# Attention and ternary FFN layer: maxima of later weights taken and sent a quarter chunk later, second group of FFN pieces a slot later, x's first tiles loaded in two pieces

## What was changed

The write of the maxima (values_out) moves from behind the third low transpose to between the fourth high and the fourth low transpose of chunks 0 and 2; their reload (values_in) moves from behind the fourth low transpose to behind the first low transpose of the next chunk. VectorE takes the maxima (w_maximum) in slot 3, ahead of the row scales, and no longer at the end of slot 2. FFN pieces 3 to 5 are issued at the end of chunk 2, not of chunk 1, and thus behind that chunk's load of weights. The first four tiles of x come in two DMAs with a semaphore each, and the first maxima of the weights are taken behind the aggregation of these tiles' statistics.

```diff
--- before.py
+++ after.py
@@ -158,7 +158,7 @@
         u_ps = [pb("u_ps0"), pb("u_ps1")]
 
 
-        x_in = [sem("x_in0"), sem("x_in1"), sem("x_in2")]
+        x_in = [sem(f"x_in{j}") for j in range(4)]
         ident_zero, ident_set = sem("ident_zero"), sem("ident_set")
         cst_set = sem("cst_set")
 
@@ -408,6 +408,12 @@
                             sp.wait_ge(pv_hi, pvs)
                         sp.wait_ge(p_hi, tiles)
                         turn_high((r + 1) % 2, i)
+                        if i == 3 and maxima:
+                            sp.wait_ge(ident_set, 1)
+                            sp.wait_ge(w_max, n + 2)
+                            if pre and r == 2:
+                                sp.wait_ge(sum_in, 16)
+                            values_out(rows_of(z, 2), both(W_MAX, z), max_out[z])
                         sp.wait_ge(ident_set, 1)
                         if not (first and r == 0):
                             sp.wait_ge(pv_done, pvs)
@@ -416,18 +422,12 @@
                         if r == BODY - 1 and i >= 1:
                             for c, tile in norm_tiles(it, norms)[i - 1:i]:
                                 turn_rows(it, c, tile)
-                        if i == 2 and maxima:
-                            sp.wait_ge(ident_set, 1)
-                            sp.wait_ge(w_max, n + 2)
-                            if pre and r == 2:
-                                sp.wait_ge(sum_in, 16)
-                            values_out(rows_of(z, 2), both(W_MAX, z), max_out[z])
-                        if i == 3 and maxima:
+                        if i == 0 and r % 2 == 1:
                             sp.wait_ge(ident_set, 1)
                             sp.wait_ge(max_out[z], 16 * turn)
                             values_in(rows_of(z, 2), 2, max_in[z])
-                        if first and r < 2 and i == CT - 1:
-                            for j in range(3 * r, 3 * r + 3):
+                        if first and r % 2 == 0 and i == CT - 1:
+                            for j in range(3 * (r // 2), 3 * (r // 2) + 3):
                                 ffn_half(j)
                         if i == 0 and pre and r == 0:
                             sp.wait_ge(sum_out, 16)
@@ -837,13 +837,15 @@
                 nc.scalar.activation(wo_hl[:, par, HI, :], wo_raw[:, par, :], ACT.Copy,
                                      scale=col(W_MUL + 2 * par + 1)).then_inc(wo_high, 1)
 
-            act.dma_start(acc_t[:, 0:CT, :], x_v[:, 0:CT, :]).then_inc(x_in[0], 16)
+            for j in range(2):
+                t = slice(CT // 2 * j, CT // 2 * (j + 1))
+                act.dma_start(acc_t[:, t, :], x_v[:, t, :]).then_inc(x_in[j], 16)
             act.wait_ge(cst_set, 1)
             nc.scalar.copy(cst[:, 62:63], cst[:, 63:64]).then_inc(table_set, 1)
             act.wait_ge(table_set, 1)
-            act.dma_start(acc_t[:, CT:AHEAD, :], x_v[:, CT:AHEAD, :]).then_inc(x_in[1], 16)
-            act.wait_ge(x_in[1], 16)
-            act.dma_start(acc_t[:, AHEAD:TILES, :], x_v[:, AHEAD:TILES, :]).then_inc(x_in[2], 16)
+            act.dma_start(acc_t[:, CT:AHEAD, :], x_v[:, CT:AHEAD, :]).then_inc(x_in[2], 16)
+            act.wait_ge(x_in[2], 16)
+            act.dma_start(acc_t[:, AHEAD:TILES, :], x_v[:, AHEAD:TILES, :]).then_inc(x_in[3], 16)
             act.wait_ge(first_scaled, 1)
             split_high(0)
 
@@ -1120,14 +1122,15 @@
                                              2.0 ** -60, 1.0 / W_SCALE, ALU.max, ALU.mult))
                 nc.vector.reciprocal(cst[:, both(W_MUL, par)], cst[:, both(W_INV, par)]).then_inc(first_scaled, 1)
 
-            dve.wait_ge(x_in[0], 16)
             for c in range(CT):
+                if c % 2 == 0:
+                    dve.wait_ge(x_in[c // 2], 16)
                 last = tile_stats(c, c)
             step(last)
-            w_maximum(0, 16 * KD, wo=False).then_inc(first_max, 1)
             for c in range(CT):
                 nc.vector.bn_aggr(mv[:, c, :], stats[:, c, :])
-            dve.wait_ge(x_in[1], 16)
+            w_maximum(0, 16 * KD, wo=False).then_inc(first_max, 1)
+            dve.wait_ge(x_in[2], 16)
             dve.wait_ge(ident_set, 1)
             for c in range(CT, CT + 2):
                 tile_stats(c, c)
@@ -1283,7 +1286,7 @@
                         dve.wait_ge(tile_step, TILE_STEPS * it + min(m, TILE_STEPS))
                     if m == 0:
                         if first:
-                            dve.wait_ge(x_in[2], 16)
+                            dve.wait_ge(x_in[3], 16)
                         else:
                             dve.wait_ge(tile_out, rows_by(it, norms))
                         if norms[1]:
@@ -1342,6 +1345,8 @@
                         if i == 3 and has_v(r, last):
                             dve.wait_ge(v_hi, g + 3)
                             v_low(1 - par, r % 2, bank_a(r))
+                        if i == 3 and r % 2 == 0 and not (last and r == 2):
+                            w_maximum(1 - r // 2, 16 * (KD + (KD + 1) * (it + 1 + r // 2))).then_inc(w_max, 1)
                         if scaling:
                             w_scale(scaled, None, 2, scales)
                         if m >= 0:
@@ -1368,8 +1373,6 @@
                             row_scales(r, g, par, begins=first and r == 0)
                         if scaling:
                             w_scale(scaled, None, 3, scales)
-                        if i == 2 and r % 2 == 0 and not (last and r == 2):
-                            w_maximum(1 - r // 2, 16 * (KD + (KD + 1) * (it + 1 + r // 2))).then_inc(w_max, 1)
                         if m >= 0:
                             norm_step(m + 2)
                         at = CT * r + i
```

## The computation

```python
def attn(x, w_qkv, w_out):            # x (4, 1024, 256), w_qkv (256, 6144), w_out (2048, 256)
    qkv = (x @ w_qkv).reshape(b, s, 48, 128)
    q, k, v = qkv[:, :, :16], qkv[:, :, 16:32], qkv[:, :, 32:]      # then heads first
    logits = einsum('bkpsd,bktd->bkpst', q, k) / 128 ** 0.5
    return softmax(logits) @ v -> heads side by side -> @ w_out
def quantize(w):                      # ternary: -1, 0, 1
    return clip(round(w / (mean(abs(w)) + 1e-8)), -1, 1)
def ffn(x, w1, w2, w3):               # w1, w2 (704, 256), w3 (256, 704)
    return (sigmoid(x @ quantize(w1).T) * (x @ quantize(w2).T)) @ quantize(w3).T
x = x + attn(layernorm(x), w_qkv, w_out)
x = x + ffn(layernorm(x), w1, w2, w3)
```

## Where the time went without the edit

| what | value |
|---|---|
| time, median of 3 (lowest, highest) | 2146.33 us (2145.4, 2146.87) |
| the profiled execution: time, span | 2145.78 us, 2143.6 us |
| busy: TensorE, VectorE, ScalarE, GpSimd | 2120.4, 1764.7, 1619.1, 1163.6 us |
| TensorE busy from 0 to 18, 18 to 60, 60 to 95 us | 5.06, 39.48, 30.89 us |
| TensorE busy from 95 to 300, 300 to 1900 us | 205.00, 1600.00 us |
| granted clock of TensorE from 60 to 95 us, from 95 us on | 0.95, 1.00 of full speed |
| TensorE's waits longer than 1 us in all: for the first maxima, for the first rows, for acc, for transposed probabilities, for the first scales | 7.7, 4.1, 3.1, 2.9, 1.8 us |
| DMA stage<-rows (the maxima, back from DRAM), issue to landing | 3.9 us (median of 64) |
| DMA pT<-p_hl (a transpose), issue to landing | 3.2 us (median of 1024) |
| DMA wo_raw<-w_out, issue to landing | 2.7 us (median of 64) |

### One profiled run, no edit

The page is one execution under the profiler, slowest core; times in us unless marked ns, Lnnn a source line. Parts: engine busy times, 40 slices in busy tenths (PEclk is TensorE's granted clock), DMA queues, the critical chain, the costliest instruction groups (busy, mean ns, idle before and its releaser), DMA issues.

```text
span 2143.6 us, 46393 instructions
## 1 busy us (share of the span) xinstructions
PE 2120.4 (99%) x13016; PEld 1145.5 (53%) x13016; DVE 1764.7 (82%) x4086; ACT 1619.1 (76%) x2346; POOL 1163.6 (54%) x619
## 2 busy tenths in 40 slices
PE   7999999999999999999999999999999999999999
PEld 4455555555555555555555555555555555555555
DVE  7688778878888888888888888888888888888876
ACT  6777777777777777777777777777777777777644
POOL 3555555555555565555556555565555555555400
PEclk9999999999999999999999999999999999999999
DMA  7998888888998888888888888888988889898621
GB/s 177 188 162 159 157 157 158 162 154 158 161 161 158 158 163 156 161 161 162 157 162 161 155 162 160 164 156 156 167 152 160 159 160 158 158 164 157 123 60 39
DMA packets 1201900, 330.09 MB, mean 154 GB/s; under 512 B 1125232, under 2 KB 1201328, under 8 KB 1201840
## 3 DMA queue, kind: packets, MB, share of 16 engines
q1 hardware_dynamic: 1197696, 325.16, 80.2%
q10 hardware_dynamic: 4144, 4.19, 0.6%
HBM read 49.28 MB, written 4.26 MB: 25 GB/s over the span
## 4 chain that ended last, share of the span: by engine, by line
PE 95%; DVE 2%; SPq 1%; DMA 1%; ACT 1%; issue 0%; POOL 0%; DVEq 0%; ACTq 0%; POOLq 0%
PE o_ps L601 30%; PE s_ps L585 30%; PE u_ps L563 15%; PE u_ps L575 8%; PE u_ps L613 4%; PE o_ps L613 4%; PE s_ps L660 3%; PE o_ps L782 1%; PE u_ps L782 1%; SPq L327 0%; DVE stage L1424 0%; DVE mx L1221 0%; ACT prob L815 0%; DMA wo_raw<-w_out 0%; DMA w_raw<-w_qkv 0%
## 5 line engine op out<-in xcount | busy, mean ns | idle before, releaser
L502 POOL TENSOR_TENSOR p_hl<-prob,p_hl 128x1024 f16<-128x1024 f32 x512 | 1090.8, 2131 | 838.2 <-ACT p_hl L824 838.2
L815 ACT ACTIVATE prob<-s_ps,nbias,cst 128x1024 f32<-128x1024 f32 x512 | 616.1, 1203 | 397.2 <-DVE nbias L1223 395.6
L1221 DVE TENSOR_REDUCE mx<-s_ps 128x1 f32<-128x1024 f32 x512 | 625.9, 1222 | 275.9 <-PE s_ps L585 269.6
L601 PE MATMUL o_ps<-pT,v 128*128 128x512 f16 x3072 | 746.2, 379 | 2.9 <-DMA pT<-p_hl 2.9
L585 PE MATMUL s_ps<-kT,qT 128*128 128x512 f16 x3072 | 746.8, 379 | 0.1
L824 ACT CAST p_hl<-prob 128x1024 f16<-128x1024 f32 x512 | 535.1, 1045 | 44.8 <-ACT prob L815 1.3
L601 PEld LDWEIGHTS o_ps<-pT,v 128*128 128x128 f16 x3072 | 300.1, 98 | 366.0 <-issue 4.5
L585 PEld LDWEIGHTS s_ps<-kT,qT 128*128 128x128 f16 x3072 | 295.0, 98 | 306.5 <-issue 0.7
L563 PE MATMUL u_ps<-xnT,w_hl 128*128 (+1 forms) x1518 | 370.3, 380 | 3.1 <-DVE acc L1248 3.1
L563 PEld LDWEIGHTS u_ps<-xnT,w_hl 128*128 128x128 f16 x1518 | 148.5, 98 | 183.1 <-issue 4.6
L575 PEld LDWEIGHTS u_ps<-w_hl,xnT 128*128 (+1 forms) x3048 | 180.8, 98 | 29.7
(11 more groups left out here) (121 smaller groups left out, 1570.5 us busy)
## 6 DMA issues: line engine op xcount, KB each, us to landing
w_raw<-w_qkv SPq DMA_DIRECT2D x132, 192.0 KB, 2.8
pT<-p_hl SPq DMA_TRANSPOSE x1024, 3.2
wo_raw<-w_out SPq DMA_DIRECT2D x64, 128.0 KB, 2.7
stage<-rows SPq DMA_DIRECT2D x64, 128.0 KB, 3.9
out<-acc SPq DMA_DIRECT2D x15, 256.0 KB, 2.1
acc<-x ACTq DMA_DIRECT2D x1, 2944.0 KB, 12.1
rows<-cst SPq DMA_DIRECT2D x64, 1.0 KB, 3.3
xnT<-stage SPq DMA_TRANSPOSE x47, 2.5
```

The lines of the kernel that those rows point to most:

```text
L502: nc.gpsimd.tensor_tensor(p_hl[:, i, LO, :], prob[:, i, :], p_hl[:, i, HI, :], ALU.subtract).then_inc(p_lo, 1)
L601: mm = nc.tensor.matmul(o_ps[c_par][:, :], v[:, par, a, t * P:(t + 1) * P], pT[:, c_par, b, t, :], start=m == 0, stop=m == len(PV) - 1)
L815: nc.scalar.activation(prob[:, i, :], s_ps[i % 2][:, :], ACT.Exp, bias=nbias[:, c:c + 1], scale=col(EXP_SC + head_par), accum_out=rsum[:, ...
L1221: nc.vector.reduce_max(mx[:, c:c + 1], s_ps[i % 2][:, :], X).then_inc(s_max, 1)
```

## Timing with the edit

The kernel needs nearly the same time, 0.26% more.

The changed kernel takes 2151.04 us (median of 11, 2149.14 to 2153.74) against 2144.85 us of the kernel before beside it (11 executions, with the three of the table above among them): a ratio of 1.0026, 95% interval 1.0018 to 1.0034, thus 3.9 to 7.3 us slower. The profiled execution took 2150.14 us, its span is 2148.2 us, 4.6 more than before.

The account below looks back on a forecast made before the run. TensorE, busy 99% of the span, was taken to bound the kernel, with only its waits in the first 95 us to win back. Terms -4.4 - 0.5 + 6.3 - 1.3 gave about 0: 2146.0 us, range 2141.5 to 2150.0.

Parts of the forecast that it names:

- with the second FFN group a chunk later [...] the loads should be there: about -4.4 us: At 87.38 us: VectorE's wo_raw wait, which cost TensorE 3.08 us and 1.3 more in a slow unit, would go; about -4.4 us.
- The reload of the maxima: Start, first reload behind a low transpose: projection of 67.35 starts near 72.3, +5 us, and +1.3 for a slow first unit.
- the 1.3 us expected back from waits that vanish: After the late reload: part of its +6.3 us swallowed by later waits that vanish, -1.3 us.
- The last high transpose ahead of the write of the maxima, -0.5: First chunk: its last high transpose goes out ahead of the write of the maxima, perhaps -0.5 us.
- The loop, 0: Loop: maxima ahead of the add at 304.49, which ends near 306.6; the unit needing it starts at 307.15; fits, 0.
- The rival put as strongest, 0.1 us in each head: Loop's 0.5 us slack missed by 0.1 us in 63 heads, 2152.5 us; slower by over 0.2% in all had 0.14.
- Loading x's first tiles in two pieces, 0 to -0.3: The x pieces: forecast to change the time by 0 to -0.3 us.

## Afterwards

### Why the prediction was wrong

**The forecast of no change (2146.0 us, at most 2150.0) missed: the kernel is slower by 0.26% (0.18 to 0.34%), at 2151.04 us. The main cause is that the second group of FFN pieces is now issued too late for ScalarE, which sums their magnitudes at fixed places of the first body.** The fourth piece goes out at 92.55 us, not 74.29; ScalarE wants it at 93.0 and has it at 97.7. With the move of the pieces alone on the kernel before, the time was already 1.0022 of before (1.0013 to 1.0031), with ScalarE waiting 9.80 us and TensorE 5.58; with the move alone undone, or the group issued two slots earlier, 1.0008 was left (0.9999 to 1.0017 both).

**The step that failed: "with the second FFN group a chunk later [...] the loads should be there: about -4.4 us", and the sum built on it.** The loads are those of the next weights, for one of which (wo_raw) VectorE stood 6.25 us in the kernel before, so that TensorE waited 3.08 us at the projection of 87.38 us and ran a unit slow. The move was priced only by what it frees, that load behind the pieces. The gain came: from 76 to 94 us the changed kernel gained 5.7 us on the kernel before, 1.0 of it at the transposed probabilities and 4.6 at this projection. But the move was not needed for it: with the pieces put back alone, VectorE read the load at 84.55 us without a wait. What failed is that no term stood for the reader of the pieces, where no wait pointed to it: in the kernel before ScalarE's sum over the fourth piece ran at 91.62 us, 17.3 us behind the issue, without one. The diff and that trace had the answer: the diff puts the issue behind the last low transpose of chunk 2, which ran from 90.71 to 91.97 us in the kernel before, thus behind the start of the sum. In the changed kernel the piece was issued at 92.55 us, half a us before ScalarE came for it, and took some 5 us to land. It cost 3.4 us between 94 and 108 us.

**The reload of the maxima: right in kind, and right in its total only because two errors offset each other.** The forecast was that the first reload, now behind the low transpose that holds the queue 3.75 us, would land near 69.3 to 69.9 us, and the projection that started at 67.35 us start near 72.3, 5 us late. It was issued at 64.50, as that transpose went out at 60.61 and not 62.26, landed at 68.0, and the projection started at 71.02, 3.67 late. Two units then ran slow, not one: +2.5 us where 1.3 was put. That both together came to +6.2, against +6.3 forecast, is luck. Of the 1.3 us expected back from waits that vanish, 1.0 came, at the transposed probabilities near 75 us.

**The last high transpose ahead of the write of the maxima, -0.5: right in kind, too small.** The first product with v of the second chunk waited 0.15, not 1.19 us, so 1.04 us came of it.

**The loop, 0: right.** The forecast was that the maxima, now ahead of VectorE's add that frees a bank for TensorE's projection, would leave some 0.5 us to spare. The add ends at 310.47 and its projection starts at 311.07; TensorE was busy 1600.00 of 1600.00 us from 300 to 1900. The rival put as strongest, 0.1 us in each head, did not happen (63 times 0.1 us on 2146.0 is 2152.3, not the 2152.5 that was put). At the end of the attention some 0.7 us were lost (3.92 us behind at 108, 4.61 at 2034), which no term had. It goes with the new places of the maxima: in the five traces that have them TensorE waits 0.5 us there for the low part of an output and 0.5 to 0.7 us are lost, in the two others with a part of the change (the maxima put back, the pieces' move alone) it doesn't, and that stretch is -0.1 to 0.2 us longer than before. How the maxima do it was not traced.

**Loading x's first tiles in two pieces, 0 to -0.3: wrong in sign by the trace.** The statistics of the first tiles came earlier (3.62, not 4.57 us), but the third DMA was issued at 3.28 us, where the second of the kernel before, with the same tiles, was issued at 2.74, and the statistics of its tiles began at 8.60, not 7.78. The first transpose came 0.83 us late; 0.4 of it was left at 43 us.

**Terms that don't add.** The late piece lands by the queue's time more than by TensorE's: in the four traces with the group at the end of chunk 2 it was issued between 90.96 and 92.55 us, while ScalarE came for it between 88.2 and 93.0. With the maxima and their trip through DRAM put back, which took away TensorE's wait of 4.14 us near 70 us, the time was still 1.0024 of before (1.0014 to 1.0033), and ScalarE's wait for the piece grew from 4.65 to 9.15 us. With the first reload of the maxima alone put back it was 1.0015 (1.0006 to 1.0024), with a wait of 6.21 us. Much of what a step ahead of such a point gains is lost at it, so a sum that was nearly right up to 94 us (0 forecast, +0.5 measured) said little of the end.

What stays open: with the pieces back, and with pieces and first reload both back, some 1.6 us remain (1.0008 and 1.0007 of before), and their intervals reach down to no loss. With both back the trace shows 0.96 us of it by the first projection of the second body, near 105 us, where TensorE waited 2.53 us behind the reload of the next maxima, and 0.5 at the end of the attention. With the pieces alone back the profiled execution was a short one and does not show it. The x pieces were never timed alone. The Trainium skill, "Perfetto Trace Analysis", section "Per-instruction lifecycle: what the profiler-reported window actually captures", says that the slice of a DMA issue does not hold the movement of the data, so that an issue that looks fast may still be on its way. The trace agrees: the issue of the fourth piece took 0.56 us, and ScalarE, which waited for the piece, went on 5.1 us after the issue had begun.

### What to carry to other kernels

When a transfer moves later in a queue, look up every reader of what it brings and the place of that read in its own engine's order, also of one that has never waited: its slack is the margin of the move. A delay that is set by a queue's time more than by the bounding engine acts as a gate, so gains ahead of it don't add to costs behind it; sum up to the gate and take the later of the two. And check whether the wait that a move is to remove would vanish for another reason of the same change: here the maxima, taken a slot later and behind a new stall, had already done it.

### What the runs showed of the hardware that had not been expected

After 4.14 us of idleness TensorE ran two whole units slow (2.74 and 2.77 us in place of 1.46): its granted clock was 0.50 of full speed, thus 1.2 of 2.4 GHz, from 71.0 to 76.1 us. After 3.08 us in the kernel before one unit was slow (2.74, then 1.59 us). With the FFN pieces and the first reload put back, after 2.30 us of idleness the next two units took 1.94 and 2.72 us (clock 0.50 from 71.2 to 73.8 us), while in the changed kernel none was slow after waits of 1.29 and 1.40 us.

An operation of VectorE on 128 x 5 values, 0.23 us at the median of 128 and at most 1.25 us in the kernel before, took 1.68 us with the FFN pieces and the first reload put back, when GpSimd's subtraction had begun ahead of it: that one ran from 66.21 to 68.33, and VectorE's ended at 68.35. It stood on TensorE's path. The Trainium skill, "SBUF — State Buffer", section "Who interferes with whom", says that VectorE, in some modes of tensor_scalar among others, and GpSimd take a shared pair of ports by a lock for the whole instruction, the later one waiting; this row agrees.

Behind the first three FFN pieces of 352 KB, with one high transpose between, the issue of a low transpose took 3.5 to 4.1 us in all eight traces, against 1.25 us at the median, and every transfer behind it in the queue went out the later for it.
